# A transformer block on eight cores: masks and weight parts of the prologue on other engines, v behind the first maxima, more idle-time matmuls ahead of x

## The chip, the cores and the metric

The kernel runs on all 8 cores of one Trainium2 chip. Each core computes two of the 16 sequences, with its own copy of the weights, and the cores exchange nothing. The time is that of the device in microseconds (us), for the slowest core. Every core has a matrix engine (PE; the load of its weights is shown as PEld), a vector engine (DVE), a scalar engine (ACT), a general engine (POOL) and an engine that issues the transfers (SP). The five run their own programs, in order, and meet at semaphores.

## What is computed

The reference, cut to its chain. x is 16 x 256 x 128 in float32; attention has 16 heads of 8 columns.

```
def attn_a(x, w_qkv, w_out):            # causal, no biases
    q, k, v = split(x @ w_qkv.T); att = q @ k.T / sqrt(8)
    att = softmax(where(tril, att, -inf)); return (att @ v) @ w_out.T
def attn_b(x, gamma, beta, W_qkv, b_qkv, W_proj, b_proj): ...   # not causal, with biases
def ffn(x, ...): ...   # gate from the mean over tokens, then 3 cycles of a 4-layer coupling net
x = x + attn_a(layernorm(x))
x = x + ffn(layernorm(x))
x = x + attn_b(layernorm(x))
x = x + ffn(layernorm(x))
```

## The kernel before

The block runs in two passes (attention and feed-forward), each over the core's two sequences. An attention works in units: a unit is one sequence and one group of 4 heads, 8 units in a pass. For a unit, PE makes q and k, then scores for the row maxima, DVE reduces these, PE turns the maxima into a row of q, and PE makes the scores again with the maxima already subtracted, which ACT turns into exponentials. The order on each engine is the order in which its block of code is written; there is no scheduler. PE also multiplies zeros (`zeros_h`, L223) in places where it would stand idle; these are called idle-time matmuls here, and their results are never read.

The change touches the prologue, ahead of unit 0. It runs as follows, with the names of the tiles and lines in the rows:

- SP issues six transfers: x of sequence 0, the weights of the first attention `wa_in`, the constants `const_in` (identity, causal mask, head masks), x of sequence 1, and the weights of the later stages.
- DVE and ACT fill rows of `km` (L177, L175). DVE takes the statistics of x (L239, L246, L252), POOL makes the reciprocal root `rstd` (L257), DVE scales x into `xn` (L263).
- Products that must be exact are made of a high and a low part. ACT rounds the weights of q and k to `wqkha` (L184, `high_parts`); the remainders `wqkla` (L197, `low_parts`) are made by POOL for k (part 1) and by DVE for q (part 0).
- `masks` (L205, L206) copies identity and causal mask to bfloat16. PE adds the causal mask with them to the scores for the maxima (L366).
- PE turns `xn` (L307, `turn_x`). ACT makes the high part `xh` (L454), DVE the low part `xl` (L533, `low_x`) and a full copy `xnT` (L534). `make_qk` is six products (L331, L332, L335 for k, and again for q); the first waits for `xh`, both parts of the weights, and the third for `xl`.
- For each group ACT copies q and k (L465, `high_parts` of the attention), DVE subtracts (L549, `low_parts`), and the heads of k are masked: two by ACT (L479, `mask_k_act`), two by DVE (L559) for group 0 or by POOL (L647) for group 1.
- `make_v` (L314) writes v, copied by ACT (L502). `scores_for_max` is L362 and L366, in three pieces to a unit; `maxima` is L570, three reductions, and L578 spreads them. `turn_max` is L375.

Within this, the first group of `make_qk` lands in two banks, so that its k part is copied as soon as it is there. The second uses one bank for both, and ACT and DVE take it once both parts are complete.

Of the kernel before, what the change touches and what calls it, by code (L numbers as in the profile page):

```python
# [15 lines left out]
ACT = mybir.ActivationFunctionType  # L16
# [7 lines left out]
P = 128  # L24
NT = NB * T // P
H, DH = 16, 8
G, HG = 4, 4
# [40 lines left out]
def slots(v):  # L68

    return v.rearrange("p (g r) -> p g r", r=GW).unsqueeze(2).broadcast_to([P, G, 3, GW])  # L70


def in_slots(w):
    return w.rearrange("p g (s r) -> p g s r", s=3)
# [64 lines left out]
def load_and_prepare(nc, S, x, const, wa, wb, wf):  # L139

    step = Steps()
    tiles = x.rearrange("b (t p) d -> p (b t) d", p=P)

    def load():
        sp = nc.sync
        sp.dma_start(S["X"][:, 0:2, :], tiles[:, 0:2, :]).then_inc(S["x0_in_sem"], 16)
        sp.dma_start(S["wa_in"][:], wa).then_inc(S["wa_in_sem"], 16)
        sp.dma_start(S["const_in"][:], const).then_inc(S["const_in_sem"], 16)
        sp.dma_start(S["X"][:, 2:4, :], tiles[:, 2:4, :]).then_inc(S["x1_in_sem"], 16)
        sp.dma_start(S["wf_in"][:], wf).then_inc(S["wf_in_sem"], 16)  # L150
        sp.dma_start(S["wb_in"][:], wb).then_inc(S["wb_in_sem"], 16)

    def clear():

        pool, q = nc.gpsimd, nc.gpsimd
        q.memset(S["zeros_h"][:], 0.0).then_inc(S["busy_ready"], 1)  # L156
        q.memset(S["minus_half"][:], -0.5)
        q.memset(S["max_row"][:], 0.0).then_inc(S["zeroed"], 1)
        pool.wait_ge(S["zeroed"], 1)
        q.affine_select(out=S["max_row"][:], in_=S["max_row"][:], compare_op=ALU.not_equal, fill=1.0,  # L160
                        base=-SL, pattern=[[-DH, HG]], channel_multiplier=1).then_inc(S["max_rowed"], 1)
        q.memset(S["mw"][:], 0.0)
        q.memset(S["vx"][:], 0.0).then_inc(S["zeroed"], 1)
        pool.wait_ge(S["zeroed"], 2)
        for w in range(2):
            ones = S["vx"][:].rearrange("p a t (n e) -> p (a t n) e", e=VB)[:, :, 32 * w + DH:32 * w + DH + 1]
            last = q.memset(ones, 1.0)
        last.then_inc(S["wv_ones"], 1)

    def max_rows(engine, groups):  # L170
        engine.wait_ge(S["max_rowed"], 1)
        for g in groups:
            dst, src = S["km"][SL:P, g, :, :], S["max_row"][SL:P, :].unsqueeze(2).broadcast_to([P - SL, HG, T])
            if engine is nc.scalar:
                last = nc.scalar.activation(dst, src, ACT.Identity)  # L175
            else:
                last = engine.tensor_copy(dst, src)  # L177
        last.then_inc(S["km_rows"], 1)

    def high_parts(ph):  # L180
        act = nc.scalar
        act.wait_ge(S["w%s_in_sem" % ph], 16)
        for n, name in enumerate(("wq", "wk")):
            last = act.activation(in_slots(S["wqkh" + ph][:, n]), slots(S["w" + ph][name]), ACT.Identity)  # L184
        last.then_inc(S["high_" + ph], 1)

    def high_parts_dve(ph):
        dve = nc.vector
        dve.wait_ge(S["w%s_in_sem" % ph], 16)
        for n, name in enumerate(("wq", "wk")):  # L190
            last = dve.tensor_copy(in_slots(S["wqkh" + ph][:, n]), slots(S["w" + ph][name]))
        last.then_inc(S["high_" + ph], 1)

    def low_parts(engine, ph, which):
        engine.wait_ge(S["high_" + ph], 1)
        for n in which:
            last = engine.tensor_tensor(in_slots(S["wqkl" + ph][:, n]), slots(S["w" + ph][("wq", "wk")[n]]),  # L197
                                        in_slots(S["wqkh" + ph][:, n]).bitcast(F32), ALU.subtract)
        last.then_inc(S["low_" + ph], 1)

    def masks():

        dve = nc.vector
        dve.wait_ge(S["const_in_sem"], 16)
        dve.tensor_copy(S["ident_h"][:], S["const"]["ident"])  # L205
        dve.tensor_copy(S["causal_h"][:], S["const"]["causal_qk"].unsqueeze(1).broadcast_to([P, HG, P])).then_inc(S["consts_h"], 1)  # L206

    def feed_forward_weights():
        q = nc.gpsimd
        q.wait_ge(S["wf_in_sem"], 16)  # L210
        q.wait_ge(S["const_in_sem"], 16)
        f = S["wf"]

        q.tensor_scalar(f["w1t"], f["w1t"], S["const"]["signs"], None, ALU.mult)
        q.tensor_scalar(S["ar3"][:], f["ar"], 0.3, None, ALU.mult)
        q.tensor_scalar(S["ar7"][:], f["ar"], 0.7, None, ALU.mult)
        q.tensor_scalar(S["cb4"][:], f["cb4"], 0.5, None, ALU.mult)
        q.tensor_scalar(S["gb3"][:], f["gb3"], 0.5, None, ALU.mult).then_inc(S["f_ready"], 1)

    def keep_busy(bank, times, rows=P):  # L220

        for _ in range(times):
            nc.tensor.matmul(S["ps"][0:rows, bank, :], S["zeros_h"][:, 0:rows], S["zeros_h"][:], start=True, stop=True)  # L223

    step.keep_busy = keep_busy
    step.load, step.clear, step.max_rows = load, clear, max_rows
    step.high_parts, step.high_parts_dve, step.low_parts = high_parts, high_parts_dve, low_parts
    step.masks, step.feed_forward_weights = masks, feed_forward_weights
    return step

# [779 lines left out]
def before_norm(p, b):  # L1010

    return 2 * NB * p + b


def after_norm(p, b):
    return 2 * NB * p + NB + b


def run(nc, S, block, pre, ln, att, ffs, out):
# [27 lines left out]
    def _(pe):  # L1047
        busy = pre.keep_busy
# [153 lines left out]
            busy(0, 5)  # L1202

        pe.wait_ge(S["busy_ready"], 1)
        busy(6, 11)
        att.turn_x(0, att.MX[2])
        busy(6, 3)
        att.make_qk(0, 0, banks[0])
        busy(6, 2)
        att.make_qk(0, 1, banks[1])  # L1210
        busy(6, 4)
        att.make_v(0)
        att.scores_for_max(0, 0, 0)
        att.scores_for_max(0, 0, 1)
        first_maxima(0)
        unit(0, 0)
        second_unit(0)
# [53 lines left out]
    def _(act):  # L1271
# [86 lines left out]

        pre.max_rows(act, (2, 3))
        pre.high_parts("a")  # L1360
        att.copy_xh(0, att.MX[2])
        att.high_parts(0, 0, banks[0])
        att.mask_k_act(0, 0)
        att.high_parts(0, 1, banks[1])
        att.copy_v_act(0)
        att.mask_k_act(0, 1)
        att.max_row(0, 0)
        for u in range(UNITS):
            unit(0, u)
# [28 lines left out]
    def _(dve):  # L1398
# [99 lines left out]
        dve.wait_ge(S["x0_in_sem"], 16)  # L1498
        ln.sums(before_norm(0, 0), 0)
        ln.moments(before_norm(0, 0))  # L1500
        pre.masks()
        norm_before(0, 0)
        pre.low_parts(dve, "a", (0,))
        dve.wait_ge(S["x1_in_sem"], 16)
        ln.sums(before_norm(0, 1), 1)
        ln.moments(before_norm(0, 1))
# [56 lines left out]
    @block.gpsimd  # L1563
    def _(pool):
        def unit(p, u):
            (B, g), n2, back = (ahead(p, u, n) for n in (0, 2, -1))
            b, inside, before = B % NB, made_inside(p, u), made_at_end(p, u - 1)
            if u == 0:
                att.mask_k_pool(*n2)
            if u == 2:  # L1570
                att.mask_k_pool(*before)
            if p == 0 and back:
                att.keep_causal_pool(*back, 1)
            if u == 2:
                att.mask_k_pool(*inside)
            elif before:
                att.mask_k_pool(*before)
            if p == 0:
                att.keep_causal_pool(B, g, 0)
            if u == 0:  # L1580
                att.mask_k_pool(*inside)
            if b == 1 and g == 2:
                ln.root(after_norm(p, 0))
            if b == 1 and g == 3:
                ffs[p].twist(0)
            if p and u in (4, 5):
                att.add_bias(NB * p + u - 4)
            if p == 0 and b == 0 and g == 2:
                pre.feed_forward_weights()

        pre.clear()
        ln.root(before_norm(0, 0))
        pre.low_parts(pool, "a", (1,))
        ln.root(before_norm(0, 1))
        att.mask_k_pool(0, 1)
        for u in range(UNITS):
            unit(0, u)
        pre.low_parts(pool, "b", (0,))
        pre.low_parts(pool, "b", (1,))
        ln.root(after_norm(0, 1))  # L1600
        ffs[0].twist(1)
        ln.root(before_norm(1, 0))
        ffs[0].first_cycle_pool(1)
        ffs[0].two_cycles_pool(1)
        ffs[0].update_pool(1)
        ln.root(before_norm(1, 1))
        for u in range(UNITS):
            unit(1, u)
        ln.root(after_norm(1, 1))
        ffs[1].twist(1)  # L1610
        ffs[1].first_cycle_pool(0)
        ffs[1].two_cycles_pool(0)
        ffs[1].update_pool(0)
# [74 lines left out]
```

## Time and profile before

| | us |
|---|---|
| median of 3 runs | 162.62 |
| lowest and highest | 162.49 and 163.54 |
| span of the profiled execution, slowest core | 160.7 |
| spans of the eight cores | 159.2 to 160.7 |
| PE busy, slowest core | 142.6 (89%) |
| DVE busy | 116.7 (73%) |
| ACT busy | 92.2 (57%) |
| POOL busy | 65.0 (40%) |

The profile is of one execution. A span runs from the first instruction of a core to its last; the page gives no other time for that execution, and 1.9 us lie between its span and the median of the runs. The busy time of PE holds the idle-time matmuls (103 of them, 34.1 us with their overlaps), so its share tells little of what bounds the kernel. The column PEclk is the clock that was granted to PE, as a share of 2.4 GHz: 1.00 is 2.4 GHz and 0.50 is 1.2 GHz.

### The profile page before, as it was taken

How to read it: one execution, taken by the hardware profiler on the slowest of the kernel's cores; microseconds unless marked ns; L12 is line 12 of the kernel's file. 1: busy time of each engine (PE TensorE's matmuls, PEld its weight loads, DVE VectorE, ACT ScalarE, POOL GpSimd, SP SyncE). 2: the span in 40 equal slices, each digit the busy share in tenths (PEclk: the TensorE clock that was granted, in tenths of full speed). 3: DMA queues.
4: the chain of work that ended last, by engine and by line, in shares of the span. 5: the costliest groups of instructions: out<-in, count | busy, mean ns of one | idle time of the engine just before them, and what ended most of it. 6: DMA issues, size and time to landing. Idle time of an engine off the chain costs nothing.

```text
span 160.7 us, 2797 instructions; the slowest of 8 cores (159.2 to 160.7 us)
## 1 busy us (share of the span) xinstructions
PE 142.6 (89%) x959; PEld 88.0 (55%) x959; DVE 116.7 (73%) x304; ACT 92.2 (57%) x221; POOL 65.0 (40%) x115
## 2 busy tenths in 40 slices
PE   6589997999999989999949995999999898989880
PEld 2156666677666654464436483687776545446230
DVE  5784967648855549788996979787996606875992
ACT  8244296768866753361543483887885693445330
POOL 7412046495535751303862433042370220189600
PEclk9977999999999996999996599999999999999999
DMA  6710000000000000000000000000000000000011
GB/s 106 235 49 0 0 0 4 2 0 8 0 0 0 4 0 0 0 4 0 0 2 0 0 0 0 4 0 0 6 0 0 0 4 0 2 0 4 2 30 33
DMA packets 1678, 2.01 MB, mean 13 GB/s; under 512 B 128, under 2 KB 1280, under 8 KB 1664
## 3 DMA queue, kind: packets, MB, share of 16 engines
q1 hardware_dynamic: 1664, 1.83, 4.5%
q8 instruction: 8, 0.13, 0.4%
q14 instruction: 6, 0.05, 0.1%
HBM read 1.57 MB, written 0.26 MB: 11 GB/s over the span
## 4 chain that ended last, share of the span: by engine, by line
PE 64%; DVE 17%; ACT 9%; issue 4%; DMA 3%; POOL 1%; SPq 1%; DVEq 0%
PE ps L223 9%; PE ps L362 8%; PE ps L413 7%; PE ps L394 6%; PE ps L375 5%; DVE rmax L570 4%; DMA const_in<-const 3%; PE ps L737 3%; ACT probs L495 2%; PE ps L391 2%; PE ps L767 2%; PE ps L335 2%; PE ps L331 2%; PE ps L332 2%; PE ps L390 2%
## 5 line engine op out<-in xcount | busy, mean ns | idle before, releaser
L570 DVE TENSOR_REDUCE rmax<-ps 128x2 f32<-128x512 f32 (+1 forms) x56 | 36.6, 687 | 10.4 <-PE ps L366 5.1
L495 ACT ACTIVATE probs<-ps 128x384 f32<-128x384 f32 (+1 forms) x64 | 33.3, 542 | 14.6 <-PE ps L391 7.5
L223 PE MATMUL ps<-zeros_h 128*128 128x512 bf16 x103 | 34.1, 440 | 1.4 <-POOL zeros_h L156 1.4
L647 POOL TENSOR_TENSOR km<-qk,const_in 96x512 fp32r<-96x512 f32 (+1 forms) x13 | 16.0, 1234 | 35.1 <-DVE qk L551 18.2
L362 PE MATMUL ps<-km,qk 96*128 96x512 f32 x56 | 23.3, 469 | 1.7 <-DVE qk L551 1.5
L257 POOL TENSOR_TENSOR rstd<-veps,minus_half 128x2 f32<-128x2 f32 x8 | 5.8, 722 | 35.2 <-DVE veps L252 35.1
L413 PE MATMUL ps<-probs,vx 128*32 128x256 f32 (+1 forms) x256 | 17.8, 358 | 0.0
L223 PEld LDWEIGHTS ps<-zeros_h 128*128 128x128 bf16 x103 | 9.4, 111 | 10.4 <-issue 5.9
L394 PE MATMUL ps<-qk,km 128*128 128x256 f32 x64 | 13.8, 313 | 0.7 <-ACT probs L495 0.7
L656 POOL TENSOR_SCALAR_AFFINE_SELECT probs<-probs 128x256 f32<-128x256 f32 x30 | 11.4, 406 | 6.5 <-ACT probs L495 6.4
L394 PEld LDWEIGHTS ps<-qk,km 128*128 128x128 f32 x64 | 10.3, 192 | 6.0 <-ACT probs L495 2.3
L362 PEld LDWEIGHTS ps<-km,qk 96*128 96x128 f32 x56 | 10.3, 197 | 4.3 <-DVE qk L551 1.9
L815 ACT ACTIVATE h<-ps,wf_in 128x256 f32<-128x256 f32 x12 | 5.5, 471 | 12.3 <-PE ps L744 10.6
L375 PE MATMUL ps<-const_in,mw 128*32 128x128 f32 x64 | 10.4, 288 | 1.8 <-DVE mw L578 1.8
L479 ACT ACTIVATE km<-qk,const_in 96x256 fp32r<-96x256 f32 x24 | 11.3, 503 | 0.8 <-DVE qk L549 0.6
L390 PE MATMUL ps<-qk,km 128*128 128x128 f32 x32 | 9.7, 302 | 1.5 <-ACT probs L495 1.5
L413 PEld LDWEIGHTS ps<-probs,vx 128*32 128x32 f32 x256 | 8.4, 109 | 4.3 <-issue 0.7
L391 PE MATMUL ps<-qk,km 128*128 128x256 f32 x32 | 10.0, 333 | 0.0
L549 DVE TENSOR_TENSOR qk<-ps,qk 32x256 fp32r<-32x256 f32 x16 | 6.7, 420 | 4.3 <-ACT qk L465 2.0
L486 ACT ACTIVATE qk<-ps 32x256 fp32r<-32x256 f32 x16 | 6.0, 377 | 6.2 <-PE ps L375 5.7
L551 DVE SCALAR_TENSOR_TENSOR qk<-ps,wb_in,qk 32x256 fp32r<-32x256 f32 x16 | 7.7, 478 | 1.7 <-ACT qk L467 1.3
L375 PEld LDWEIGHTS ps<-const_in,mw 128*32 128x32 f32 x64 | 5.9, 112 | 4.9 <-DVE mw L578 2.3
(147 smaller groups left out, 282.8 us busy)
## 6 DMA issues: line engine op xcount, KB each, us to landing
wf_in<-weights_f SPq DMA_DIRECT2D x1, 436.0 KB, 6.3
wb_in<-weights_b SPq DMA_DIRECT2D x1, 389.0 KB, 6.8
X<-x_in SPq DMA_DIRECT2D x2, 128.0 KB, 3.9
wa_in<-weights_a SPq DMA_DIRECT2D x1, 256.0 KB, 4.6
y_out<-X SPq DMA_DIRECT2D x2, 128.0 KB, 1.9
const_in<-const SPq DMA_DIRECT2D x1, 194.5 KB, 4.7
```

What stands on the lines that cost most here:

```text
L223: nc.tensor.matmul(S["ps"][0:rows, bank, :], S["zeros_h"][:, 0:rows], S["zeros_h"][:], start=True, stop=True)
L362: last = pe.matmul(m, qk[0:SL, g, 0, t * P:(t + 1) * P], km[0:SL, g, heads, 0:keys], start=True, stop=True)
L375: last = pe.matmul(TR[SL:P, t * P:(t + 1) * P], mw[:, u % 2, t, :], ident, start=True, stop=True)
L390: pe.matmul(s[:, T:3 * P], km[:, g, i, P:T], q[:, P:T], start=True, stop=True)
L391: last = pe.matmul(s[:, 0:T], km[:, g, i, 0:P], q, start=False, stop=True, skip_group_check=True)
L394: last = pe.matmul(s[:, c * T:(c + 1) * T], km[:, g, i, c * P:(c + 1) * P], q, start=True, stop=True)
L413: last = pe.matmul(O[32 * i:32 * i + 32, n * T + skip:(n + 1) * T], vx[:, b, c, col:col + 32], probs[:, u % 2, i, c * T:(c + 1) * T - skip ...
L479: last = act.activation(km[0:SL, g, i, :], qk[0:SL, g, 1, :].bitcast(F32), ACT.Copy, scale=S["const"]["head_rows"][0:SL, i:i + 1])
L495: act.activation(probs[:, u % 2, i, 0:cols], ST[i % 2][:, 0:cols], ACT.Exp, scale=scale).then_inc(S["ex"], 1)
L570: dve.reduce_max(rmax[:, u % 2, t, heads], MX[n % 3][:, 0:cols].rearrange("p (i k) -> p i k", k=keys), AX).then_inc(S["red"], 1)
L647: pool.tensor_tensor(km[0:SL, g, 0:n, :], qk[0:SL, g, 1, :].bitcast(F32).unsqueeze(1).broadcast_to([SL, n, T]), S["const"]["head_rows"][0: ...
L656: last = pool.affine_select(out=w, in_=w, compare_op=ALU.is_ge, fill=0.0, base=0, pattern=[[0, 2], [1, P]], channel_multiplier=-1)
```

## The change

`masks` moves from DVE to ACT and stands there behind the high parts of the weights. Part 1 of `low_parts` moves from POOL to DVE, and both parts stand ahead of the scaling of x on DVE. `make_v` moves behind the first two pieces of `scores_for_max` on PE, and on ACT the copy of v moves behind the masking of k for group 1. The idle-time matmuls of the prologue become 17 and 2 in place of 11, 3, 2 and 4.

```
 def masks():
-        dve = nc.vector
-        dve.wait_ge(S["const_in_sem"], 16)
-        dve.tensor_copy(S["ident_h"][:], S["const"]["ident"])
-        dve.tensor_copy(S["causal_h"][:], S["const"]["causal_qk"].unsqueeze(1).broadcast_to([P, HG, P])).then_inc(S["consts_h"], 1)
+        act = nc.scalar
+        act.wait_ge(S["const_in_sem"], 16)
+        act.activation(S["ident_h"][:], S["const"]["ident"], ACT.Identity)
+        act.activation(S["causal_h"][:], S["const"]["causal_qk"].unsqueeze(1).broadcast_to([P, HG, P]), ACT.Identity).then_inc(S["consts_h"], 1)
...
 tensor
         pe.wait_ge(S["busy_ready"], 1)
-        busy(6, 11)
+        busy(6, 17)
         att.turn_x(0, att.MX[2])
-        busy(6, 3)
+        busy(6, 2)
         att.make_qk(0, 0, banks[0])
-        busy(6, 2)
         att.make_qk(0, 1, banks[1])
-        busy(6, 4)
-        att.make_v(0)
         att.scores_for_max(0, 0, 0)
         att.scores_for_max(0, 0, 1)
+        att.make_v(0)
...
 scalar
         pre.high_parts("a")
+        pre.masks()
         att.copy_xh(0, att.MX[2])
         att.high_parts(0, 0, banks[0])
         att.mask_k_act(0, 0)
         att.high_parts(0, 1, banks[1])
+        att.mask_k_act(0, 1)
         att.copy_v_act(0)
-        att.mask_k_act(0, 1)
...
 vector
         ln.moments(before_norm(0, 0))
-        pre.masks()
+        pre.low_parts(dve, "a", (1,))
+        pre.low_parts(dve, "a", (0,))
         norm_before(0, 0)
-        pre.low_parts(dve, "a", (0,))
...
 gpsimd
         ln.root(before_norm(0, 0))
-        pre.low_parts(pool, "a", (1,))
         ln.root(before_norm(0, 1))
```

On DVE, behind the statistics of the first sequence (`stats`, `mv`, `veps`) and ahead of those of the second, the rows move like this:

```order
 L252 TENSOR_SCALAR veps<-mv 128x2
-L205 CAST ident_h<-const_in 128x128
-L206 CAST causal_h<-const_in 128x512
-L263 TENSOR_SCALAR xn<-X,mv,rstd 128x128 x2
-L197 TENSOR_TENSOR wqkla<-wa_in,wqkha 128x384
+L197 TENSOR_TENSOR wqkla<-wa_in,wqkha 128x384 x2
+L263 TENSOR_SCALAR xn<-X,mv,rstd 128x128 x2
```

The two casts are gone, and the scaled x now stands behind two weight parts in place of two casts.

On PE, behind the last product of the second `make_qk` (`xl`, `wqkha`), before:

```order
L335 MATMUL ps<-xl,wqkha 96x256
L223 MATMUL ps<-zeros_h 128x512 x4
L314 MATMUL ps<-wa_in,xnT 128x128 x2
L362 MATMUL ps<-km,qk 128x512
L366 MATMUL ps<-causal_h,ident_h 128x512
L362 MATMUL ps<-km,qk 128x512
L366 MATMUL ps<-causal_h,ident_h 128x2x128
```

and with the change:

```order
L335 MATMUL ps<-xl,wqkha 96x256
L362 MATMUL ps<-km,qk 128x512
L366 MATMUL ps<-causal_h,ident_h 128x512
L362 MATMUL ps<-km,qk 128x512
L366 MATMUL ps<-causal_h,ident_h 128x2x128
L314 MATMUL ps<-wa_in,xnT 128x128 x2
```

The four idle-time matmuls are gone, and v (L314) moved behind the first two pieces of the scores.

## Rows read from the trace of the kernel before

**Rows 1.** Spans and granted clocks of the cores, one row to a core.

```profile
core 1: 160.6 us, clock 0.956
...
core 3: 159.2 us, clock 0.978
...
core 5: 160.7 us, clock 0.957
```

**Rows 2.** Chain of waits that ended last, core 5: start us, us, what.

```profile
1.79 4.71 DMA const_in<-const
...
13.08 1.27 PE ps L223 x4
14.35 0.44 PE ps L314 x4
15.29 1.90 DVE rmax L570 x3
```

**Rows 3.** PE in order of time, core 5: start us, us, what [idle before <-releaser].

```profile
1.37 4.87 PE L223 MATMUL ps<-zeros_h 128*128 128x512 bf16 x11 [1.37 <-POOL zeros_h L156]
8.33 0.44 PE L307 MATMUL ps<-const_in,xn 128*128 128x128 f32 x2 [2.08 <-DVE xn L263]
8.60 0.81 PE L223 MATMUL ps<-zeros_h 128*128 128x512 bf16 x3
...
12.88 1.47 PE L223 MATMUL ps<-zeros_h 128*128 128x512 bf16 x4
...
14.55 0.47 PE L362 MATMUL ps<-km,qk 96*128 96x512 f32 x1
```

**Rows 4.** Stretches of core 5, engine busy time; PEclk is third from the end.

```profile
6.30:8.40 2.10, 0.07 (x1) 0.07 (x2) 1.89 (x5) 0.50 (x2) 1.07 (x2) 1.00 0.89 311
8.40:12.00 3.60, 3.31 (x15) 2.07 (x16) 2.93 (x12) 1.80 (x5) 0.70 (x1) 0.77 0.07 26
12.00:14.50 2.50, 2.50 (x13) 1.66 (x12) 1.00 (x3) 0.82 (x3) 0.20 (x1) 0.65 0.00 0
56.00:66.00 10.00, 9.30 (x59) 4.82 (x59) 7.08 (x25) 4.06 (x13) 4.02 (x8) 0.83 0.00 0
80.00:98.00 18.00, 14.30 (x66) 9.21 (x65) 15.11 (x37) 9.87 (x22) 7.28 (x10) 0.81 0.00 0
```

**Rows 5.** ACT in order of time, core 5.

```profile
5.87 0.94 ACT L184 ACTIVATE wqkha<-wa_in 128x384 fp32r<-128x384 f32 x2 [1.79 <-DMA wa_in<-weights_a]
8.80 0.38 ACT L454 ACTIVATE xh<-ps 128x256 fp32r<-128x256 f32 x1 [2.00 <-PE ps L307]
...
11.26 0.91 ACT L479 ACTIVATE km<-qk,const_in 96x256 fp32r<-96x256 f32 x2
13.12 0.65 ACT L465 ACTIVATE qk<-ps 96x256 fp32r<-96x256 f32 x2 [0.95 <-PE ps L335]
```

**Rows 6.** POOL in order of time, core 5.

```profile
6.88 1.05 POOL L197 TENSOR_TENSOR wqkla<-wa_in,wqkha 128x384 fp32r<-128x384 f32 x1 [0.56 <-ACT wqkha L184]
```

**Rows 7.** DVE in order of time, core 5.

```profile
6.99 1.28 DVE L263 TENSOR_SCALAR xn<-X,mv,rstd 128x128 f32<-128x128 f32 x2
8.19 0.55 DVE L197 TENSOR_TENSOR wqkla<-wa_in,wqkha 128x384 fp32r<-128x384 f32 x1
8.66 0.47 DVE L239 BATCH_NORM_STATS2 stats<-X 128x6 f32<-128x128 f32 x2
...
9.53 0.42 DVE L533 TENSOR_TENSOR xl<-ps,xh 128x256 fp32r<-128x256 f32 x1
...
11.26 0.61 DVE L559 TENSOR_SCALAR km<-qk,const_in 96x256 fp32r<-96x256 f32 x2
...
13.80 0.87 DVE L549 TENSOR_TENSOR qk<-ps,qk 32x256 fp32r<-32x256 f32 x2 [1.47 <-ACT qk L465]
```

**Rows 8.** DVE in order of time, core 1.

```profile
7.79 0.59 DVE L263 TENSOR_SCALAR xn<-X,mv,rstd 128x128 f32<-128x128 f32 x2
```

**Rows 9.** Groups by line and shape, core 5: busy us, mean ns, idle before.

```profile
L175 ACT ACTIVATE km<-max_row 32x1024 fp32r<-32x1024 f32 x2 | 2.0, 1043 | 0.0
```

**Rows 10.** Core 3: ACT, then DVE, in order of time.

```profile
6.10 0.94 ACT L184 ACTIVATE wqkha<-wa_in 128x384 fp32r<-128x384 f32 x2 [2.03 <-DMA wa_in<-weights_a]
...
14.90 1.29 DVE L570 TENSOR_REDUCE rmax<-ps 128x4 f32<-128x512 f32 x2 [0.24 <-PE ps L366]
```

**Rows 11.** Two stretches of core 3, columns as in rows 4.

```profile
56.00:66.00 10.00, 8.79 (x61) 4.46 (x59) 7.26 (x26) 4.21 (x16) 4.02 (x8) 1.00 0.00 0
80.00:98.00 18.00, 13.91 (x76) 9.19 (x77) 16.56 (x40) 10.10 (x22) 8.02 (x10) 0.99 0.01 1
```

More of the change, by code:

```diff
@@ L201, in masks @@
     def masks():
[L203 to L206, printed above, removed]
+        act = nc.scalar
+        act.wait_ge(S["const_in_sem"], 16)
+        act.activation(S["ident_h"][:], S["const"]["ident"], ACT.Identity)
+        act.activation(S["causal_h"][:], S["const"]["causal_qk"].unsqueeze(1).broadcast_to([P, HG, P]), ACT.Identity).then_inc(S["consts_h"], 1)
     def feed_forward_weights():
@@ L1204, in _ @@
         pe.wait_ge(S["busy_ready"], 1)
-        busy(6, 11)
+        busy(6, 17)
         att.turn_x(0, att.MX[2])
-        busy(6, 3)
+        busy(6, 2)
         att.make_qk(0, 0, banks[0])
-        busy(6, 2)
         att.make_qk(0, 1, banks[1])
-        busy(6, 4)
-        att.make_v(0)
         att.scores_for_max(0, 0, 0)
         att.scores_for_max(0, 0, 1)
+        att.make_v(0)
         first_maxima(0)
@@ L1360, in _ @@
         pre.high_parts("a")
+        pre.masks()
         att.copy_xh(0, att.MX[2])
@@ L1364, in _ @@
         att.high_parts(0, 1, banks[1])
+        att.mask_k_act(0, 1)
         att.copy_v_act(0)
-        att.mask_k_act(0, 1)
         att.max_row(0, 0)
@@ L1500, in _ @@
         ln.moments(before_norm(0, 0))
-        pre.masks()
+        pre.low_parts(dve, "a", (1,))
+        pre.low_parts(dve, "a", (0,))
         norm_before(0, 0)
-        pre.low_parts(dve, "a", (0,))
         dve.wait_ge(S["x1_in_sem"], 16)
@@ L1592, in _ @@
         ln.root(before_norm(0, 0))
-        pre.low_parts(pool, "a", (1,))
         ln.root(before_norm(0, 1))
```

## The prediction

> **What bounds the kernel now.** I read the spans of the cores first: they end between 159.2 and 160.7 us, and the two at the ends differ in the granted clock, 0.978 against 0.957 [rows 1]. The time is that of the slowest, so I work on core 5 and check core 3, whose weights land later. Then the chain of waits from its start: it begins with the transfer of the constants, runs over the scaled x, and reaches the first reduction of the maxima at 15.29 [rows 2]. From there DVE, PE and ACT hand each other unit after unit, and nothing behind that point waits for anything in the prologue except through this reduction. So **the start of the first reduction is the hinge**: what it gains, the span gains, until the clock of PE interferes.
>
> What holds it is seen on PE. The chain goes over four idle-time matmuls and v directly ahead of the scores [rows 2]. They cost that much because PE is at 1.2 GHz there: 11 idle-time matmuls end at 6.24, PE stands for 2.08 us, is at 2.4 GHz for the next three (0.81 us), and then the granted clock falls, to a mean of 0.77 from 8.4 to 12.0 and 0.65 from 12.0 to 14.5 [rows 3, 4]. The fall follows the idle stretch 6.3 to 8.4, in which PE was busy 0.07 us [rows 4].
>
> **The change, part by part, on core 5.**
>
> *The x chain on DVE.* The casts go. In their place DVE waits for the high parts of the weights: these end at 5.87 + 0.94 = 6.81 [rows 5], and POOL began its part 0.07 later, at 6.88 [rows 6]. Two low parts at 0.47 from one start to the next (8.19 to 8.66 [rows 7]) put the scaled x at 6.88 + 0.94 = 7.82. It took 1.28 beside POOL's part [rows 6, 7] and took 0.59 on core 1, where it ran behind that part [rows 8]. POOL now has none, so it takes 0.59 and ends at 8.41, against 8.27 before: 0.14 later. From the end of the scaled x to `xh` on ACT it was 0.53 (8.27 to 8.80 [rows 5, 7]), so `xh` is made from 8.94 to 9.32. DVE's statistics of the second sequence lie in between: they start 0.08 before the scaled x ends (the low part did, 8.19 against 8.27) and took 0.87 to the start of `xl` (8.66 to 9.53 [rows 7]), which leads to 9.20. So `xl` waits for `xh` and starts at 9.36, **0.17 earlier** than 9.53. Bounds: if POOL's part was not what stretched the scaled x, it takes 1.28 and `xl` comes at 10.05, 0.52 later than now; if DVE's two parts cost nothing, `xl` starts at 9.20 at the earliest, since the statistics stand ahead of it. I take 9.36, as core 1 has the very instruction without company.
>
> Beside this the Trainium skill (GPSIMD Engine Reference, § 8 Key points) says that POOL shares its SBUF interfaces with DVE and contends with DVE instructions in a 2-port mode or with two SBUF inputs. The trace agrees for the scaled x, 1.28 against 0.59 [rows 7, 8]. By the same rule a low part on DVE, which has two SBUF inputs, would suffer beside POOL; the move leaves POOL nothing to do there.
>
> *The masks on ACT.* No row has these two on ACT. Their bounds: 384 columns take about 0.5 (two in 0.94 [rows 5]) and 1024 take 1.04 [rows 9], so 128 and 512 columns together are at least 0.5 and at most 1.5; I take 0.9, between them by size. They begin at 6.81 and end at 7.7, at worst 8.3. ACT stood idle for 2.00 ahead of `xh` [rows 5], which now wants it at 8.94. The cover is complete, and it would be gone if the masks ended 0.6 later than the worst case. The Trainium skill (ScalarE: Activation LUTs, § Rules for kernel authors) advises the vector engine, not the scalar one, for plain arithmetic; its figures in § What ACT_TABLE_LOAD costs give 0.29 and 0.61 for the two, an estimate of 0.9. By that rule the move loses. It costs ACT more and costs the path nothing, as ACT has the gap.
>
> *From `xl` to the first reduction.* The third product follows `xl`, then come the copy of k, its low part, its masks, and the low part of q, all of which I shift by the same 0.17: DVE's masks start at 11.09, ACT's too, and end there at 12.00 (0.91 [rows 5]). The low part of q ends at about 12.16, and that releases the first scores at 12.2. PE is free by then, as the second `make_qk` has no idle-time matmuls around it and 6 products at 2.4 GHz. The chain before put them at 14.55 [rows 3]. From the start of the scores to the first reduction it was 0.74 (14.55 to 15.29), so the reduction could run at 12.95. But DVE has the low parts of group 1 ahead of it in order. These wait for ACT: copy of q and k 12.02 to 12.67 (0.65 [rows 5]), then 0.03 to DVE and 0.87 [rows 5, 7], to 13.57. **The first reduction starts at 13.60 in place of 15.29: 1.69 us earlier.** DVE, not PE, is what comes late there next. v (0.61) and its copy lie beside DVE's work. The masks of k on POOL, 0.03 behind DVE's first of the two low parts, are ready at about 14.3, and the fourth reduction wants its scores at 13.60 + 1.90 + 0.1 = 15.6, so they cost nothing.
>
> *The idle-time matmuls.* Eleven took 4.87 at 1.2 GHz, 0.44 each; three took 0.81 at 2.4 GHz, 0.27 each [rows 3]. The six more cost 1.6 to 2.6, and end at 7.9 to 8.9, where x can be turned at 8.47. At the near end they cost nothing; at the far end they put x back by 0.4. I take the near end, since the granted clock was up when PE next had work at 8.60, and sustained work is what goes before it. PE's idle time ahead of x then falls from 2.08 to under 1 us. I expect **the clock to stay at 2.4 GHz** through the prologue. The idle time does not vanish: it comes back as about 1 us between the products and the scores, in short pieces.
>
> **The sum.** Core 5: 160.7 - 1.7 = 159.0. Core 3: high parts at 6.10, 0.23 later than on core 5 [rows 5, 10], so its first reduction is at 13.60 + 0.23 = 13.83, against 14.90 [rows 10], a gain of 1.07 and an end at 158.2. That holds if it keeps its clock. Core 3 runs 144.3 us from its first reduction to its end (159.2 - 14.90), core 5 145.4 (160.7 - 15.29). What differs is the clock later on: core 5 has 0.83 and 0.81 in the two stretches where core 3 has 1.00 and 0.99 [rows 4, 11]. A shift of the whole program by 1 to 2 us can change which cores fall there. If core 3 does, it ends at 13.83 + 145.4 = 159.2. So the slowest core ends between 159.0 and 159.3; I take 159.15, a gain of 1.55. Median 162.62 and profile 160.7 are 1.9 apart, and I carry that over: 162.62 - 1.55 = **161.1**.
>
> **The rivals.**
>
> *The clock falls all the same*, because the idle stretch is moved rather than filled. For it: a gap before x is left, there are 19 idle-time matmuls in place of 20, and the pauses behind `make_qk` have none. Against it: no pause is near the 2.08 us that came before the fall. Much of the cost would hide, as the scores wait for DVE until 12.2 anyway, but the part behind the first reduction would run at 1.2 GHz: half of the gain, 0.8, is left, so 161.8. Chance 0.18.
>
> *It lands better.* If the shift takes the slowest cores out of the first low stretch, they gain a part of the 1.1 us between cores 3 and 5 as well: 162.62 - 1.7 - 0.6 = 160.3. For it: core 3 does without that stretch now [rows 11]. Against it: with eight cores one tends to be caught. Chance 0.14.
>
> *Slower: x waits for the weights.* The scaled x needed the constants and now needs the weights too, on DVE in order. The first reduction is at the start of the high parts plus 7.73 (13.60 - 5.87). It is later than 15.29 once the weights land after 7.6, and each us of lateness costs one. They landed at 5.87 and 6.10 here; the same queue delivers them ahead of the constants, which landed at 6.50 [rows 2]. A landing at 9.2 would give +1.6, 164.3. Chance 0.04.
>
> *It does nothing*, as the low clock reappears in the later stretches: one more low stretch on the slowest core costs what separates cores 3 and 5, 1.1, and leaves 162.62 - 1.55 + 1.1 = 162.2. Chance 0.14.
>
> **How the numbers follow.** The forecast, 160.7 to 161.4, has 0.50; the clock 0.18; the better landing 0.14; nothing 0.14; slower 0.04. The range is 160.3 to 162.3, which leaves out the slower case and the ends of others. One per cent, 1.63 us, is about what a measurement of this kernel can tell from no change; the forecast's gain of 1.55 lies just inside it. Faster by over 1% (below 161.0): the better landing and a little over half of the forecast, 0.41. Slower by over 1%: 0.04. Within 1%: 0.55.
>
> **What would show it.** In the new profile of the slowest core: the first reduction at 13.6 (right) or above 14.5 (wrong), with DVE's low parts directly ahead of it and the scores done before. The scaled x twice in 0.6. PEclk 1.00 from 8 to 14 on all cores. The masks on ACT over before 8.3, with idle time behind them. The 17 idle-time matmuls over before x is turned. `xl` at 9.2 to 9.5. The prediction is wrong if the clock drops within the first 20 us, or if the span gains much less than the first reduction does.

## The result, and the profile after

The changed kernel takes 160.84 us (median of 4 runs, 160.44 to 161.56) against 162.88 for the kernel before on the same chip (162.49 to 163.54): a ratio of 0.9885, 95% interval [0.9849, 0.9921]. The forecast was 161.1, a ratio of 0.991. The profiled execution took 160.44 in all, 1.7 more than its longest span. Some executions of every kernel here are a few per cent longer, with a lower granted clock on one die; the medians below count them and the ratios leave them out.

The spans and granted clocks of the cores answer to [rows 1]. The slowest is now core 2.

```profile
core 0: 158.6 us, clock 0.967
...
core 2: 158.7 us, clock 0.967
core 3: 156.3 us, clock 0.987
...
core 5: 158.3 us, clock 0.987
```

PE of core 2 in order of time (against [rows 3]):

```profile
1.37 5.52 PE L223 MATMUL ps<-zeros_h 128*128 128x512 bf16 x17 [1.37 <-POOL zeros_h L156]
8.31 0.44 PE L307 MATMUL ps<-const_in,xn 128*128 128x128 f32 x2 [1.42 <-DVE xn L263]
8.58 0.59 PE L223 MATMUL ps<-zeros_h 128*128 128x512 bf16 x2
...
12.10 0.47 PE L362 MATMUL ps<-km,qk 96*128 96x512 f32 x1 [1.01 <-DVE qk L549]
```

DVE of core 2 (against [rows 7]):

```profile
6.71 1.03 DVE L197 TENSOR_TENSOR wqkla<-wa_in,wqkha 128x384 fp32r<-128x384 f32 x2 [1.20 <-ACT wqkha L184]
7.66 0.60 DVE L263 TENSOR_SCALAR xn<-X,mv,rstd 128x128 f32<-128x128 f32 x2
...
9.20 0.42 DVE L533 TENSOR_TENSOR xl<-ps,xh 128x256 fp32r<-128x256 f32 x1
...
10.94 0.61 DVE L559 TENSOR_SCALAR km<-qk,const_in 96x256 fp32r<-96x256 f32 x2
...
12.41 0.87 DVE L549 TENSOR_TENSOR qk<-ps,qk 32x256 fp32r<-32x256 f32 x2 [0.41 <-ACT qk L465]
13.31 1.29 DVE L570 TENSOR_REDUCE rmax<-ps 128x4 f32<-128x512 f32 x2
```

ACT of core 2 (against [rows 5]):

```profile
5.74 0.94 ACT L184 ACTIVATE wqkha<-wa_in 128x384 fp32r<-128x384 f32 x2 [1.67 <-DMA wa_in<-weights_a]
6.59 0.30 ACT L205 ACTIVATE ident_h<-const_in 128x128 bf16<-128x128 f32 x1
6.79 0.61 ACT L206 ACTIVATE causal_h<-const_in 128x512 bf16<-128x512 f32 x1
8.78 0.38 ACT L454 ACTIVATE xh<-ps 128x256 fp32r<-128x256 f32 x1 [1.38 <-PE ps L307]
```

Stretches of core 2, PEclk third from the end (against [rows 4]):

```profile
6.30:8.40 2.10, 0.68 (x4) 0.18 (x3) 1.69 (x6) 1.11 (x3) 0.02 (x1) 1.00 0.93 305
8.40:12.00 3.60, 2.65 (x16) 1.70 (x16) 2.87 (x11) 2.18 (x6) 0.70 (x1) 1.00 0.11 43
12.00:14.50 2.50, 2.40 (x14) 1.48 (x14) 2.03 (x5) 1.61 (x6) 1.04 (x1) 1.00 0.00 0
56.00:66.00 10.00, 8.81 (x45) 4.74 (x42) 8.14 (x30) 3.57 (x13) 2.63 (x6) 0.83 0.00 0
80.00:98.00 18.00, 14.38 (x69) 9.29 (x70) 15.01 (x36) 9.90 (x22) 7.38 (x10) 0.81 0.00 0
```

The first reduction starts at 13.31, 1.98 earlier than on the slowest core before (15.29), and the rest of the program takes 145.4 on both (158.7 - 13.31, 160.7 - 15.29). So all of the gain in the span of the slowest core is made ahead of the first reduction. On the mean of the eight cores the reduction comes 1.6 earlier (13.3 for 14.9) and the span is 2.0 shorter (157.9 for 159.8); the other 0.4 comes later, where two cores in place of four take some 145.4 for the rest. On none of the eight cores does the clock fall in the prologue. The two low stretches later are still there.

### The profile page after: what moved, and what is told of

It is laid out like the page before. It is cut to its first block, busy times and chain, and to the rows that moved or that the text cites. A ratio compares the mean times of both kernels' runs of the same rounds, so it can differ in the third digit from the quotient of the medians.

```text
span 158.7 us, 2786 instructions; the slowest of 8 cores (156.3 to 158.7 us)
## 1 busy us (share of the span) xinstructions
PE 139.4 (88%) x949; PEld 87.0 (55%) x958; DVE 116.1 (73%) x303; ACT 92.8 (58%) x223; POOL 64.0 (40%) x114
## 4 chain that ended last, share of the span: by engine, by line
PE 62%; DVE 17%; ACT 10%; issue 4%; DMA 3%; POOL 1%; SPq 0%; DVEq 0%
PE ps L362 8%; PE ps L223 8%; PE ps L413 7%; PE ps L394 6%; PE ps L375 5%; DVE rmax L570 4%; DMA wa_in<-weights_a 3%; PE ps L737 3%; PE ps L391 2%; PE ps L767 2%; ACT probs L495 2%; PE ps L331 2%; PE ps L390 2%; PE ps L335 2%; PE ps L773 2%
## 5 line engine op out<-in xcount | busy, mean ns | idle before, releaser
L223 PE MATMUL ps<-zeros_h 128*128 128x512 bf16 x95 | 30.1, 423 | 2.1 <-POOL zeros_h L156 1.4
L394 PE MATMUL ps<-qk,km 128*128 128x256 f32 x64 | 13.7, 311 | 0.7 <-ACT probs L495 0.7
L815 ACT ACTIVATE h<-ps,wf_in 128x256 f32<-128x256 f32 x12 | 5.5, 470 | 12.3 <-PE ps L744 10.6
L479 ACT ACTIVATE km<-qk,const_in 96x256 fp32r<-96x256 f32 x24 | 11.3, 503 | 1.4 <-DVE qk L549 1.1
```

Source lines behind the costliest of these rows:

```text
L394: last = pe.matmul(s[:, c * T:(c + 1) * T], km[:, g, i, c * P:(c + 1) * P], q, start=True, stop=True)
L479: last = act.activation(km[0:SL, g, i, :], qk[0:SL, g, 1, :].bitcast(F32), ACT.Copy, scale=S["const"]["head_rows"][0:SL, i:i + 1])
```

## The experiments

All times are compared with the kernel before, run on the same chip in the same rounds; where two ratios come from different chips, I compare the ratios and not the times. `R` is the start of the first reduction, `xl` to `R` the part of the chain behind the x chain, in the profiled execution.

**The idle-time matmuls alone.** The kernel before with the new counts.

```
-busy(6, 11); turn_x; busy(6, 3); make_qk(0, 0); busy(6, 2); make_qk(0, 1); busy(6, 4); make_v(0); scores
+busy(6, 17); turn_x; busy(6, 2); make_qk(0, 0); make_qk(0, 1); make_v(0); scores
```

> The kernel before with only the counts of the idle-time matmuls changed, to 17 and 2 in place of 11, 3, 2 and 4; every engine keeps its work and its order otherwise. Theory 1, the clock: nearly all of the gain is PE kept at 2.4 GHz through the prologue, and the moved masks and weight parts are worth little. Then PEclk is 1.00 from 8 to 14 us on all cores, the first reduction starts near 13.6 (9.53 for xl as before, and 4.1 from there, as the changed kernel has it from 9.06 to 13.18), and the time is 0.98 to 0.99 of before, about that of the changed kernel. Theory 2, the moves: POOL's and DVE's relief carries it; then the first reduction stays at 14.5 or later and the ratio is 0.995 or more.

Measured: 161.16, ratio 0.9905 [0.9873, 0.9938]. `xl` to `R` is 4.11 on all cores (5.19 to 5.76 before). No clock fell in the prologue. PE alone carries most or all of the gain; DVE, ACT and POOL were untouched.

**The moves alone.** The changed kernel with the old counts.

> The changed kernel with the old counts of the idle-time matmuls (11, 3, 2, and 4 ahead of the scores). Theory 1, the clock: it falls after the idle stretch ahead of x as before, the four matmuls stand in front of the scores, and most of the gain is lost: ratio to before 0.995 to 1.005, first reduction at 14.3 or later on the slow cores. Theory 2, the moves: the ratio is near 0.99, with the first reduction at the start of the high parts plus 7.6.

Measured: 163.25, ratio 1.0005 [0.997, 1.004]. The moved masks, weight parts and v give nothing in the time, which is that of the slowest core, as long as PE is slow in the prologue. Theory 1 holds in both runs, theory 2 in neither. On the average core the moves do give something: over the executions that the ratio counts, the mean span is 158.7 against 159.6 before, and in the trace the mean `R` is 14.0 against 14.9. The slowest core does not share it (161.5 against 161.2). PE was slow on six cores; on cores 5 and 6 it was not, `R` was at 12.3 and 12.5, and `xl` to `R` 4.11. Core 2 of this run shows how a clock is to be read:

```profile
1.36 4.88 PE L223 MATMUL ps<-zeros_h 128*128 128x512 bf16 x11 [1.36 <-POOL zeros_h L156]
...
9.71 0.42 PE L332 MATMUL ps<-xh,wqkla 128*96 128x256 f32 x1
...
11.35 0.28 PE L332 MATMUL ps<-xh,wqkla 128*96 128x256 f32 x1
```

and the stretch of the same core, PEclk third from the end:

```profile
8.40:12.00 3.60, 3.60 (x19) 2.55 (x17) 2.07 (x8) 1.78 (x5) 0.70 (x1) 1.00 0.12 46
```

PEclk says 1.00, yet the same product takes 0.42 at 9.7 and 0.28 at 11.3: PE was at 1.2 GHz from the start (eleven idle-time matmuls in 4.88, 0.44 each), and the column is 1.00 until the first change is recorded. The Trainium skill (TensorE: Matmul & The Clock Gate, Part 1, Seeing it yourself) warns that recorded clock events are not to be fully trusted; the trace agrees, as 0.42 beside 1.00 shows.

**11 in place of 17 ahead of x**, in the changed kernel.

> The changed kernel with 11 idle-time matmuls ahead of x in place of 17, all else as changed. This makes the rival of the prediction, the clock that falls all the same. Theory 1 as the prediction had it: the granted clock falls to 0.50 in the prologue on most cores, the first reduction is only 0.2 to 0.5 later than in the changed kernel, since the scores wait for DVE, and the time is 0.3 to 0.9 us above the changed kernel (ratio to before 0.991 to 0.997). Rival: the low clock costs nothing here, as everything it slows is hidden behind ACT and DVE, and the ratio equals that of the changed kernel.

Measured: 161.56, ratio 0.9902 [0.9868, 0.9936]. The clock fell in the prologue on six of the eight cores. Core 2, stretches, then DVE:

```profile
8.40:12.00 3.60, 3.60 (x16) 2.67 (x15) 2.70 (x10) 1.94 (x5) 0.70 (x1) 0.57 0.09 36
12.00:14.50 2.50, 2.31 (x14) 1.34 (x13) 1.77 (x5) 1.88 (x6) 1.04 (x1) 0.94 0.00 0
```

```profile
9.10 0.42 DVE L533 TENSOR_TENSOR xl<-ps,xh 128x256 fp32r<-128x256 f32 x1
...
12.76 0.87 DVE L549 TENSOR_TENSOR qk<-ps,qk 32x256 fp32r<-32x256 f32 x2 [0.67 <-ACT qk L465]
13.66 1.89 DVE L570 TENSOR_REDUCE rmax<-ps 128x4 f32<-128x512 f32 x3
```

From `xl` to `R` it is 4.56 here (4.28 to 4.57 on the six cores, 4.11 on the two others) and 4.11 in the changed kernel: the low clock costs up to 0.46 once no idle-time matmuls stand between the products. That is the prediction's own rival, and it costs less than the prediction priced it. Against the moves alone (1.0005) this run leaves out only the idle-time matmuls behind x, 2 for 3, 2 and 4, and that alone gives 1%. The interval is too wide to tell the cost in time, 0.17% by the medians of the ratios, from nothing.

**17 ahead of x, and nothing else**, in the kernel before: `busy(6, 11)` becomes `busy(6, 17)`, the 3, 2 and 4 behind stay.

> The kernel before with 17 idle-time matmuls ahead of x in place of 11, and nothing else: the 3, 2 and 4 behind stay. It parts two causes that the first runs left together. Theory A, the clock: what held the first reduction was PE at 1.2 GHz; kept at 2.4 GHz, the ratio is near that of the idle-time matmuls alone (0.9905). Theory B, the queue: the 2 and 4 idle-time matmuls stand in front of products and scores in PE's order and cost 1.0 even at 2.4 GHz (with the old counts, a core that kept its clock had xl at 8.88 and its first reduction at 13.71, 4.83 later, against 4.1 without them), so that the clock alone gives a third to a half: ratio 0.994 to 0.997, and 4.7 to 5.1 from xl to the first reduction.

Measured: 160.88, ratio 0.9847 [0.9813, 0.9881]. Theory B falls: six more idle-time matmuls alone give at least all of the gain. PE of core 3, then DVE:

```profile
10.64 0.61 PE L223 MATMUL ps<-zeros_h 128*128 128x512 bf16 x2
...
11.79 1.04 PE L223 MATMUL ps<-zeros_h 128*128 128x512 bf16 x4
12.66 0.61 PE L314 MATMUL ps<-wa_in,xnT 128*128 128x128 f32 x4
13.03 0.48 PE L362 MATMUL ps<-km,qk 96*128 96x512 f32 x1
```

```profile
12.83 0.87 DVE L549 TENSOR_TENSOR qk<-ps,qk 32x256 fp32r<-32x256 f32 x2 [0.41 <-ACT qk L465]
13.78 1.88 DVE L570 TENSOR_REDUCE rmax<-ps 128x4 f32<-128x512 f32 x3
```

The scores come at 13.03, later than they could, but `R` is 4.16 behind `xl` (9.62), because DVE is busy with the low parts until 13.7 in any case. The core on which theory B rested, core 2 of the moves alone, had not kept its clock: PEclk misled me. Four cases stand side by side, `xl` to `R`: low clock with the matmuls behind 5.2 to 5.8 (4.8 to 6.0 in the moves alone), low clock without them 4.3 to 4.6, full clock with them 4.16, full clock without them 4.11. Either edit takes away most of the loss, which is there only where both stand together. Whether 0.9847 is really below 0.9905 stays open, as the intervals touch.

**v back ahead of the first maxima**, in the changed kernel, on PE and on ACT.

> The changed kernel with v back ahead of the first maxima on PE, and its copy ahead of the masks of k for group 1 on ACT. Theory: the move of v is worth nothing, since the first scores wait for the low part of q on DVE (1.0 us of idle time on PE ahead of them in the changed kernel), v takes 0.61 and fits in there; first reduction unchanged, ratio to the changed kernel within 0.2%. Rival: the copy of v (0.45 on ACT) ahead of the masks puts the fourth reduction back and costs 0.3 to 0.5 us.

Measured: 160.74, ratio 0.9886 [0.9839, 0.9932], `xl` to `R` 4.11: the move of v is worth nothing that can be measured.

**The k part of the weights back on POOL**, in the changed kernel.

> The changed kernel with the low part of the k weights back on POOL (behind the first reciprocal root); DVE makes only the q part ahead of the scaled x. Theory of the prediction: POOL's part and the scaled x run at the same time and hold each other, the scaled x takes 1.1 to 1.4 in place of 0.59, and the 0.47 that DVE saves is lost again; the first reduction is at the start of the high parts plus 7.6, within 0.2 of the changed kernel, and the time within 0.3%. Rival: no mutual hold, the scaled x takes 0.6, x comes 0.47 earlier, and the first reduction comes up to 0.3 earlier.

Measured: 161.58, ratio 0.9883 [0.9855, 0.9911]. Core 0 in order of time, DVE and POOL:

```profile
7.08 0.56 DVE L197 TENSOR_TENSOR wqkla<-wa_in,wqkha 128x384 fp32r<-128x384 f32 x1 [1.56 <-ACT wqkha L184]
7.12 1.37 POOL L197 TENSOR_TENSOR wqkla<-wa_in,wqkha 128x384 fp32r<-128x384 f32 x1 [0.80 <-ACT wqkha L184]
7.55 1.28 DVE L263 TENSOR_SCALAR xn<-X,mv,rstd 128x128 f32<-128x128 f32 x2
```

The scaled x takes 1.28 in place of 0.60, and ends 0.34 behind POOL's part. POOL's part takes 1.37, against 0.99 to 1.17 on the cores of the kernel before, where DVE's low part comes only behind it. The prediction expected DVE's low part to suffer beside POOL; here it began 0.04 before POOL's and took 0.56 as ever (0.55 in [rows 7]), and the longer one was POOL's. No run has POOL's part with DVE idle. What DVE saves it loses again, and a little more: `R` is 7.79 behind the high parts (13.90 - 6.11) against 7.57, just outside the 0.2 that I expected, and the time is the same.

**The scaled x ahead of the weight parts**, in the changed kernel.

> The changed kernel with the scaled x ahead of both weight parts on DVE. It tests what the prediction set down for the x chain. The scaled x no longer waits for the weights; x is turned near 7.0 or when the 17 idle-time matmuls end (6.9 to 8.1), the weight parts end at the start of the high parts plus 2.0 and the statistics of the second sequence still stand ahead of xl, so xl starts only where it does now or up to 0.2 earlier (0.87 behind the weight parts). Theory: the first reduction moves by less than 0.3, the ratio to before is 0.985 to 0.990, as the changed kernel. Rival: the chain over x is what counts, xl comes 0.6 earlier, and the time falls by 0.4% more.

Measured: 161.32, ratio 0.9866 [0.984, 0.9892]. x is turned at 7.0 to 7.9 and yet `xl` starts at 8.7 to 9.4. The statistics of the second sequence stand ahead of it, 0.87 to 0.89 from their start to `xl`, and on four of the eight cores (0, 4, 5 and 6) they wait a further 0.2 to 0.5 for their transfer. The changed kernel shows the same wait on core 3, whose weights landed early (L184 at 4.10). DVE:

```profile
7.80 0.49 DVE L239 BATCH_NORM_STATS2 stats<-X 128x6 f32<-128x128 f32 x2 [0.61 <-DMA X<-x_in]
...
8.68 0.42 DVE L533 TENSOR_TENSOR xl<-ps,xh 128x256 fp32r<-128x256 f32 x1
```

**The constants' transfer ahead of the weights'**, in the changed kernel: two lines of `load` change places.

> The changed kernel with the transfer of the constants issued ahead of that of the weights, so that the weights land later. It makes the prediction's slower case in small: each us by which the high parts start later puts the first reduction back by the same (start of the high parts plus 7.6), and the time too. The weights should land 0.3 to 0.8 later: ratio to before 0.990 to 0.995. Rival: the order of issue changes little, as both transfers share the same 16 engines, and the landing moves by less than 0.2.

Measured: 163.23, ratio 0.9972 [0.9941, 1.0003]. The high parts start at 6.50 to 7.27 on the eight cores, against 4.10 to 6.40. Core 5, ACT and DVE:

```profile
6.92 0.94 ACT L184 ACTIVATE wqkha<-wa_in 128x384 fp32r<-128x384 f32 x2 [2.84 <-DMA wa_in<-weights_a]
...
14.51 1.89 DVE L570 TENSOR_REDUCE rmax<-ps 128x4 f32<-128x512 f32 x3
```

`R` is 7.59 behind them, as it is 7.57 in the changed kernel (5.74 and 13.31). Each us by which the high parts start later puts `R` back by one, and most of the gain is gone. The landing moved more than I expected, and the ratio with it (0.990 to 0.995 expected).

This run says one thing more, on the clock. The 17 idle-time matmuls end at 6.8 to 7.7, but x comes later, so that PE stands idle for 1.6 to 2.7 us ahead of it. In the kernel before, pauses of 1.9 to 2.7 went before a fall on all eight cores. Here the clock fell on one (core 1, behind a pause of 2.00) and stayed up on seven. Core 0, PE, whose products take 0.28 as at full clock:

```profile
9.83 0.44 PE L307 MATMUL ps<-const_in,xn 128*128 128x128 f32 x2 [2.74 <-DVE xn L263]
...
10.94 0.28 PE L332 MATMUL ps<-xh,wqkla 128*96 128x256 f32 x1
...
11.99 0.28 PE L335 MATMUL ps<-xl,wqkha 128*96 128x256 f32 x1
```

So the length of the pause alone does not decide whether the clock falls; with six more matmuls ahead of it a pause as long as before was mostly harmless.

**The x chain first on DVE**, from the changed kernel. The orders in short:

```
-low_parts(1); low_parts(0); norm_before(0, 0); sums, moments (sequence 1); low_x; first_units
+norm_before(0, 0); low_parts(1); low_parts(0); low_x; sums (sequence 1); first_units with moments in it
-busy(6, 17) ... busy(6, 2)
+busy(6, 14) ... busy(6, 3)
```

> The changed kernel with DVE's order turned for the x chain: scaled x, the two weight parts, xl and xnT, and only then the statistics of the second sequence (its moments behind the low part of q of group 0); 14 idle-time matmuls ahead of x and 3 behind it. In the changed kernel and with x ahead of the weight parts, xl stood behind these statistics and so behind the landing of the second x. Theory: xl starts at the start of the high parts plus 2.3 (0.94, and two parts) or at 7.9 at the earliest, the first reduction at 12.2 to 13.0 on all cores, 0.5 to 1.0 earlier than in the changed kernel, and the ratio to before is 0.981 to 0.985. Rival: ACT and DVE between q and the first reduction take up what the x chain gains, or the clock falls, and the ratio stays at 0.987 to 0.990.

Measured: 158.91, ratio 0.9742 [0.9716, 0.9767]. DVE of core 6:

```profile
6.88 1.02 DVE L197 TENSOR_TENSOR wqkla<-wa_in,wqkha 128x384 fp32r<-128x384 f32 x2
7.99 0.42 DVE L533 TENSOR_TENSOR xl<-ps,xh 128x256 fp32r<-128x256 f32 x1
...
12.21 1.29 DVE L570 TENSOR_REDUCE rmax<-ps 128x4 f32<-128x512 f32 x2
```

`R` is at 12.15 to 13.06 on the eight cores (12.79 to 13.97 in the changed kernel), 0.6 to 0.9 earlier. The ratio fell by 1.4%, more than the 0.4 to 0.6% of that and below the 0.981 to 0.985 expected. What gives the remainder is not settled. The mean of all cores' spans over the executions is 1.1 below that of the changed kernel (156.5 for 157.6), the slowest core's 2.0 (157.2 for 159.2, medians of five and four executions), so a part of it may be which cores the later low stretches caught.

**Later pauses of PE filled**, in the changed kernel: 6 idle-time matmuls ahead of the second `turn_max` of the second attention, 6 in place of 1 ahead of its first scores.

> The changed kernel with idle-time matmuls in two later pauses of PE: 6 ahead of the second turn_max of the second attention (PE idle 1.85 there), and 6 in place of 1 ahead of its first scores (PE idle 1.76). Theory: the low clock near 84 and near 95 us goes, the stretch from the first reduction to the end takes 143.1 to 144.0 on all cores in place of 144.4 to 145.4 on the slow ones, and the ratio to before is 0.978 to 0.984. Rival: the low clock there is hidden behind DVE, or the fill delays the work behind it, and the ratio stays at 0.988 or more.

Measured: 159.65, ratio 0.9766 [0.9737, 0.9795], a little better than the 0.978 to 0.984 expected. The rival falls. From `R` to the end it takes 143.0 to 144.1 on seven of the eight cores; on core 2, where PEclk is 0.50 from 12.6 to 19.4, it takes 145.8.

**Idle-time matmuls everywhere, nothing moved**, from the kernel before.

> The kernel before with nothing but idle-time matmuls changed: 17 and 2 in the prologue, and 6 and 6 in the two later pauses. Theory, the clock: prologue (0.9905 alone) and later pauses (0.9766 against 0.9885 of the changed kernel, 1.2%) add up to 0.977 to 0.981 with no work moved between engines. Rival, the later fill needs the moved prologue: 0.985 or more.

Measured: 159.55, ratio 0.9778 [0.9757, 0.98]. With 0.9905 for the prologue alone, the two later fills give some 1.3%. From `R` to the end it takes 143.0 to 143.1 on six of the eight cores.

**Both**: the x chain first and the later pauses filled.

> The turned order of DVE's x chain together with the filled later pauses. If the two add up, 0.9766 and whatever the turned order gives below the changed kernel: ratio to before 0.970 to 0.974, about 158.5 to 159. If they do not (the shift moves other stretches under the low clock), 0.975 to 0.978.

Measured: 158.09 (157.71 to 158.26), ratio 0.9682 [0.9661, 0.9703]: faster than the kernel before and the changed one, and better than the 0.970 to 0.974 that I expected. It falls short of the sum of its two parts as measured (0.9742 + 0.9766 - 0.9885 = 0.9623), by hardly more than the intervals allow, so whether they add up in full stays open. Its slowest core, 7, in the two later stretches:

```profile
56.00:66.00 10.00, 8.56 (x50) 4.77 (x47) 8.67 (x31) 4.15 (x14) 2.56 (x6) 1.00 0.00 0
80.00:98.00 18.00, 16.63 (x91) 10.22 (x90) 16.56 (x38) 11.18 (x25) 7.43 (x10) 1.00 0.00 1
```

PE is busy 16.6 in the second stretch (14.4 in the changed kernel's core 2), and the clock stays up. The rest behind `R` takes 143.0 (156.3 - 13.26).

## Why the prediction was right, and where it was not

The time (160.84 for 161.1) and the way to it came out, with several steps off. The time was closer than the gain. The gain was 2.04 (162.88 - 160.84), and 1.55 was forecast; the kernel before took 162.88 and not the 162.62 that the sum started from, and that hid half of the difference, by luck. The 1.9 carried over from profile to median was too much as well: it set the span of one execution against the median of others, and within one execution the difference was 1.7.

- *The hinge.* Right on the slowest core: the span moved with the first reduction, 1.98 against 2.0 in the span. Behind it 145.4 was left on the slowest core, as on core 5 before. The sum itself had taken a core between the two kinds, at 159.15, and the span was 158.7.
- *The x chain.* Right where the weights are what x waits for: `xl` is 3.46 behind the start of the high parts (3.49 forecast), the scaled x takes 0.60 alone, and 1.28 with POOL's part back. The masks take 0.81 on ACT (0.9 forecast), and 1.38 of idle time is left behind them. Missed: "the statistics stand ahead of it" took their 0.87 for their whole price and left out that they wait for the second x. On core 3 the rule from the weights gives 4.10 + 7.73 = 11.83; it was 12.79. An early landing of the weights is not paid out.
- *From `xl` to the first reduction.* Right in its mechanism: DVE's low parts of group 1 come late, and the scores are ready before. 4.24 forecast, 4.11 measured; ACT starts its copy of q and k 0.81 behind the start of its masks (10.94, 11.75), not 0.91, so that the low parts begin earlier.
- *The idle-time matmuls.* Right: the 17 ended at 6.9 to 8.2, always before x was turned, and the clock stayed up on all cores. They ended earlier than the bounds of 7.9 and 8.9 on seven of the eight cores, as the clock rose while they ran (17 in 5.52 on core 2), so the near end was right as to the cost, nothing. PE's idle time ahead of x was to fall below 1 us; it was 0.1 to 1.4. The reason given was the shorter pause. That was argued and not shown: with the constants ahead of the weights, pauses of 1.6 to 2.7 left the clock up on seven of eight cores.
- *The clock as a rival.* Mis-sized. "Half of the gain" was to go if it fell. When it did fall, with 11 ahead of x, `R` was 0.45 later and the ratio 0.9902 in place of 0.9885. The price was set as if all behind the reduction ran at 1.2 GHz, but PE rises again before it matters (PEclk 0.57 in 8.4 to 12.0, 0.94 in 12.0 to 14.5).
- *What carries the gain.* The sum treated the edits as one chain and gave no edit its own share. The runs do: 17 in place of 11 gives all of it (0.9847), or fewer idle-time matmuls behind x most of it (0.9902 against 1.0005, both with 11 ahead and the moves). All moves of work together give nothing on the slowest core without one of the two (1.0005), though 0.9 on the average core, and v is worth nothing that can be measured (0.9886 without the move). The POOL move saves on one side what it costs on the other.
- *Slower, if the weights land late.* The mechanism is real and its price was right, 1 us for each us (7.59 behind the landing). Only the landing did not come so late here: the high parts started at 4.10 to 6.40 in the changed kernel, and at 7.27 at the latest with the constants first.
- *One per cent.* I gave 0.55 to a change within 1% and 0.41 to more. The ratio is 1.15% below one, the less likely of the two, and its interval holds both.

## What to carry to other kernels

Matrix-engine time lost at a low clock shows as long matmuls on the chain, not as waits, so look for it in the duration of one and the same product at two times; put idle-time matmuls ahead of the pause that goes before the fall, and take them out of the place where it hurts. Here either gave most of the gain. An idle-time matmul costs next to nothing where another engine ends last (0.05 for the 2 and 4 at full clock), and full price where PE is slow. Before an engine's work is moved, ask which transfer each instruction ahead of the critical one waits for: turning the order so that the second sequence's statistics no longer stand ahead of `xl` gave more than moving work between engines.

## What the runs showed of the hardware

- PEclk is 1.00 ahead of the first recorded change, whatever the clock was: products of 0.42 at 9.7 beside a PEclk of 1.00, and 0.28 from 11.3 on. Core 0 of the same run had products of 0.41 until 13.0.
- A pause of PE of the same length does not always bring a fall: 1.9 to 2.7 us brought one on all eight cores with 11 matmuls ahead, 1.6 to 2.7 us on one of eight with 17.
- How long the rest of the program takes behind `R` depends on where the clock falls later. In the profiled executions it took 143.0 to 143.2 on cores where it fell nowhere, 143.4 to 143.8 where it fell once briefly near 84, 144.3 to 144.5 near 95, 144.8 to 145.0 for longer near 83, 145.3 to 145.5 near 60 and 83, 146.2 to 146.4 near 84 and 97. Cores with the same program fell into different cases in the same execution. A few cores had falls elsewhere (near 59 or near 134 alone, or ahead of 20) and took 143.3 to 145.8. This spread of 3 us is more than the 2.0 that the change brings, and the largest of eight sets the time.
- The order of issue moves a landing by more than its place: with the constants issued first, the high parts, which wait for the weights, started at 6.50 to 7.27 on the eight cores in place of 4.10 to 6.40, while the weights' own issue moved by one place. How far the two transfers slow each other no run shows.
